# Context products and the grouped attention behind them in one program, with weighing in pairs in the biased attention

## What was changed

- The context stage and the grouped attention become one program without a barrier between them. Tiles of the first are reused by the second: the probabilities lie where the context tiles were, the keys of odd groups where the split context was, the values where query weights and key weights were.
- The keys of the first group are stored as soon as their two units are made. In the last chunk the pieces are loaded before the other keys are stored. The four scans of the last pair but one move behind key units 1, 2, 3 and 5 of the last chunk, and those of the last pair, formerly after the barrier, behind its value blocks 1 to 4.
- GpSimd fills the values' constant columns before the chunks, and the ones for the second group's keys after its value copies. The pieces of the second group's keys are released after 1, 4, 7, 10, 13 and 16 scans of the later sets, where they were released after 5, 10, ... 30 of a count that began with the four scans of the first set.
- ScalarE does one exponential in the last chunk.
- The biased attention keeps four tiles of transposed probabilities instead of two, and weighs two units in one run of matmuls after every even unit's transposes.
- The experts' weights are laid out packed by partition in DRAM, so that one partition's part is one run.

```diff
-def context_products(nc, c):
+def context_and_shared_attention(nc, c):
...
+        wk, wv, wq_once = c.wk, c.wv, c.wq_once
+        qf = c.q_space.rearrange("p (g s) -> p g s", g=GH)
+        ctx_tile = [c.tile_space[:, i * KT * CH:(i + 1) * KT * CH].rearrange("p (k t) -> p k t", k=KT) for i in range(2)]
+        probT = [c.tile_space[:, i * SET * SETW:(i + 1) * SET * SETW].rearrange("p (b s) -> p b s", b=2) for i in range(PT)]
+
+        part_space = sb("ctx_parts_then_keys1", [P, 2 * SPLIT * KT * CH], F32R)
+        ctx_part = [part_space[:, i * SPLIT * KT * CH:(i + 1) * SPLIT * KT * CH].rearrange("p (a k t) -> p a k t", a=SPLIT, k=KT) for i in range(2)]
+        gkeys = [c.gqa_keys, part_space[:, 0:HT]]
+
+        wq_space = sb("gqa_wq_then_v0", [P, KT * NH * QR])
+        wq = wq_space[:, :].rearrange("p (k h q) -> p k h q", k=KT, h=NH)
+        gv = [t[:, 0:2 * NB * VW].rearrange("p (n d) -> p n d", d=VW) for t in (wq_space, c.weights_space)]
+
+        w_space = sb("kv_parts_then_qb", [P, 2 * SPLIT * KT * W], F32R)
+        wk_part, wv_part = (w_space[:, i * SPLIT * KT * W:(i + 1) * SPLIT * KT * W].rearrange("p (a k w) -> p a k w", a=SPLIT, k=KT) for i in range(2))
+        qb = [w_space[:, i * SETW:(i + 1) * SETW] for i in range(2)]
+        kept = [c.weights_space[:, 2 * NB * VW + i * SETW:2 * NB * VW + (i + 1) * SETW] for i in range(2)]
...
         SLOTS = (0, 2, 4, 6)
+        LAST_SLOTS = (1, 2, 3, 4)
+        AT_END = (1, 2, 3, 5)
+        FIRSTS = len(SLOTS) * pairs
         block = ctx.enter_context(nc.Block())
         scan_banks = c.ps[:, RING:RING + 2, 0:HC]
 
@@ -265,21 +339,32 @@
         def unit_bank(ch, u):
             return c.bank((PER * ch + u) % RING)
 
+        def first_scan(i, n):
+            return [(len(SLOTS) * i + n, i, n // SET, n % SET)]
+
+        def scans_after_keys(ch, u):
+
+            return first_scan(pairs - 2, AT_END.index(u)) if ch == n_chunks - 1 and u in AT_END else []
+
         def scans_in(i, par, b):
 
+            if par == 1 and i == pairs - 1:
+                return first_scan(i, LAST_SLOTS.index(b)) if b in LAST_SLOTS else []
             if par == 1 and i > 0 and b in SLOTS:
-                n = SLOTS.index(b)
-                return [(len(SLOTS) * (i - 1) + n, i - 1, n // SET, n % SET)]
+                return first_scan(i - 1, SLOTS.index(b))
             return []
 
...
+            def store_first_keys(i, par):
+                sp.wait_ge(k_low, KU * (2 * i + par) + 2)
+                for part in range(SPLIT):
+                    sp.dma_start(c.k1_dram[part, par, :, i * CH:(i + 1) * CH], keys[par][0:KVA, part, 0, :].bitcast(F32)).then_inc(k1_stored[par], 16)
+
             def store_keys(i, par):
                 sp.wait_ge(k_low, KU * (2 * i + par + 1))
-                for part in range(SPLIT):
-                    sp.dma_start(c.k1_dram[part, par, :, i * CH:(i + 1) * CH], keys[par][0:KVA, part, 0, :].bitcast(F32)).then_inc(k1_stored[par], 16)
...
             sp.wait_ge(ones_set, 1)
             for ch, i, par in chunks():
                 if ch + 2 < n_chunks:
                     load(ch + 2)
+                store_first_keys(i, par)
+                if ch == n_chunks - 1:
+                    load_pieces(i)
                 store_keys(i, par)
                 if par == 0 and i > 0:
                     load_pieces(i - 1)
                 if par == 1:
-                    if i == pairs - 1:
-                        load_pieces(i)
                     store_values(i)
+
+            sp.wait_ge(next_ones_set, 1)
+            for g in range(1, GH):
+                free, free_at, pace = (b_made, SINGLES * GRP // SET * (g - 1), PACE) if g >= 2 else (a_made, 1, 3)
+                for side in range(2):
+                    for rep in range(3):
+                        sp.wait_ge(free, free_at + pace * (3 * side + rep))
+                        sp.dma_start(gkeys[g % 2][SIDE * side + rep * HD:SIDE * side + (rep + 1) * HD, :].bitcast(F32),
+                                     c.k1_dram[rep % SPLIT, side, g * HD:(g + 1) * HD, :]).then_inc(keys_in[g % 2], 16)
+            for par in range(2):
+                sp.wait_ge(c.k2_stored[par], 16 * SPLIT * 2 * KT * (T // CH // 2))
+            sp.wait_ge(c.v_stored, 16 * (T // CH // 2))
+            sp.wait_ge(v1_kept, n_chunks)
+            load_relative(c, sp)
...
+            pool.wait_ge(q_low, 2 * GH)
+            pool.wait_ge(w_low, 2)
+            for g in range(2):
+                pool.memset(gv[g][:, :, HD:VW], 0.0).then_inc(v_set, 1)
+                pool.wait_ge(v_set, 2 * g + 1)
+                pool.memset(gv[g][:, :, HD:VM], 1.0).then_inc(v_set, 1)
             for ch, i, par in chunks():
                 pool.wait_ge(v_kept, BLK * (ch + 1))
                 pool.tensor_copy(c.gqa_v_raw[:, :, par * NB + i * BLK:par * NB + (i + 1) * BLK, :],
                                  vals[:, 0:NKV, par * BLK:(par + 1) * BLK, :]).then_inc(v1_kept, 1)
+
+            for g in range(2):
+                pool.wait_ge(v1_kept, n_chunks)
+                pool.tensor_copy(gv[g][:, :, 0:HD], v_raw[:, g, :, :]).then_inc(v_placed, 1)
+            pool.wait_ge(v_made, BLK * n_chunks)
+            pool.memset(gkeys[1].bitcast(F32), 1.0).then_inc(next_ones_set, 1)
+            for g in range(2, GH):
+                pool.wait_ge(weighed, STEPS * GRP // SET * (g - 1))
+                pool.tensor_copy(gv[g % 2][:, :, 0:HD], v_raw[:, g, :, :]).then_inc(v_placed, 1)
...
+                    for s in scans_after_keys(ch, u):
+                        first(*s)
...
+            pe.wait_ge(v_kept, BLK * n_chunks)
+            pe.wait_ge(scan_maxed, FIRSTS)
+            for i in range(HEADSTART):
+                scan(i)
+            turned_scores(0)
...
+                if ch + 1 == n_chunks:
+                    act.wait_ge(ctx_low, n_chunks)
+                    act.activation(probT[0][:, 0, 0:1], c.eps[:, 0:1], ACT.Exp)
...
+            dve.wait_ge(v_made, BLK * n_chunks)
+            negate(0, None)
...
-    FIRST = [(ch, r, ch * HC, HC) for ch in range(HT // HC - 2, HT // HC) for r in range(SET)]
...
-            sp.wait_ge(ones_set, 1)
-            for g in range(1, GH):
-                free, free_at = (b_made, SINGLES * GRP // SET * (g - 1)) if g >= 2 else (a_made, PACE)
...
-    sp.dma_start(c.moe_w[n % TILES_KEPT].rearrange("p (k n) -> p k n", n=EF if n % 2 == 0 else D), tiled(w)).then_inc(c.moe_in[n % TILES_KEPT], 16)
+    sp.dma_start(c.moe_w[n % TILES_KEPT], w).then_inc(c.moe_in[n % TILES_KEPT], 16)
...
-    return {"gate_w": t["gate_w"], "W1": t["W1"], "b1": t["b1"].reshape(NE, ET, P).transpose(0, 2, 1), "W2": t["W2"], "b2": t["b2"]}
+    def packed(w, tiles):
+        return w.reshape(NE, tiles, P, -1).transpose(0, 2, 1, 3).reshape(NE, P, -1)
+    return {"gate_w": t["gate_w"], "W1": packed(t["W1"], KT), "b1": t["b1"].reshape(NE, ET, P).transpose(0, 2, 1), "W2": packed(t["W2"], ET), "b2": t["b2"]}
...
+    RING = 4
...
-            def weigh(e):
+            def weigh_two(e):
                 h, n = divmod(e, UNITS)
                 if n == 0:
                     pe.wait_ge(v_placed, h + 1)
                     if h >= 2:
                         pe.wait_ge(head_done, h - 1)
-                for u, (b0, b1) in enumerate(cuts):
-                    pe.wait_ge(prob_kept[u], e + 1)
-                    for b in range(b0, b1):
-                        k = n * BLK + b
-                        lane = k % 4
-                        mm = pe.matmul(acc[h % 2][VW * lane:VW * (lane + 1), 0:S], v[h % 2][:, k, :],
-                                       probT[e % 2][:, b, :], start=(k < 4), stop=(k >= NB - 4))
+                for u in range(len(cuts)):
+                    pe.wait_ge(prob_kept[u], e + 2)
+                for j in range(2 * BLK):
+                    k = n * BLK + j
+                    lane = k % 4
+                    mm = pe.matmul(acc[h % 2][VW * lane:VW * (lane + 1), 0:S], v[h % 2][:, k, :],
+                                   probT[(e + j // BLK) % RING][:, j % BLK, :], start=(k < 4), stop=(k >= NB - 4))
                 mm.then_inc(weighed, 1)
 
             def fold(h):
                 pe.wait_ge(acc_kept, h + 1)
                 pe.matmul(acc[h % 2][:, S:S + VM], kept_acc[h % 2][:, :], c.lane_fold[:, :], start=True, stop=True).then_inc(folded, 1)
 
-            pe.wait_ge(v_set, 4)
             for a in range(0, A_LEAD, 2):
                 scores(a)
             for e in range(ALL):
                 if e % 2 == 0 and e + A_LEAD < ALL:
                     scores(e + A_LEAD)
                 turn(e)
-                if e > 0:
-                    weigh(e - 1)
-                if e % UNITS == 1 and e > UNITS:
+                if e % 2 == 0 and e > 0:
+                    weigh_two(e - 2)
+                if e % UNITS == 2 and e > UNITS:
                     fold(e // UNITS - 1)
-            weigh(ALL - 1)
+            weigh_two(ALL - 2)
...
-                if e >= 2:
```

(129 more changed lines are left out.)

264 lines of the change are left out of this document (53 added, 211 removed).

## The program it belongs to

```python
x = x + grouped_attention(norm(x), ctx)        # 16 heads, 4 key/value heads of 16 dims, 12,544 context rows
x = x + relative_attention(norm(x))            # 128 rows, causal
x = x + local_transformer(norm(x))             # 6 layers on 128 rows
# second block
h = norm(x)
s = q(h) @ k(ctx).T / 4 + bias                 # 16 heads x 128 x 12544; bias is 103 MB, read once
z = h + (softmax(s) @ v(ctx)) @ Wo.T ; z = norm(z + ffn(norm(z))) ; x = x + z
x = x + gated_recurrence(norm(x))
x = x + experts(norm(x))                       # 8 experts, 2 chosen per row; all 8 are computed
```

## The kernel as it stood

| | |
|---|---|
| median of 3 runs | 1478.62 us |
| profiled execution, its own time | 1470.64 us |
| span of its trace | 1468.9 us, mean granted clock 0.932 |
| busy over the span | PE 89%, VectorE 64%, ScalarE 58%, GpSimd 8% |
| last chunk: first key matmul, first value matmul | 212.77 us, 220.16 us |
| last scan of the context stage to first scan of the grouped attention | 228.20 to 234.53 us |
| granted clock 240 to 245, 245 to 250 and 250 to 260 us | 0.50, 0.56, 1.00 |
| last piece of the second group's keys, issued | 272.51 us |
| weighing of the biased attention, first and last matmul | 935.3 to 1337.9 us |
| bias, maximum and running score of one unit (VectorE) | 1089 ns x224 |
| copies of the transposed blocks: ScalarE, VectorE | 587 ns, 553 ns |
| exponential of one unit (ScalarE) | 1047 ns |
| experts' first product waiting for another engine | none in the trace; the matmuls of line 1777 waited 0.3 us in all |

### Its profile

One profiled execution on the slowest core, in us unless ns is written; L12 is line 12 of the kernel. 1 busy time (PEld: TensorE's weight loads), 2 busy tenths in 40 slices (PEclk: granted clock), 3 DMA queues, 4 the chain that ended last, 5 costly groups with the idle time before them and its releaser, 6 DMA issues. The chain is left out here.

```text
span 1468.9 us, 30808 instructions
## 1 busy us (share of the span) xinstructions
PE 1314.3 (89%) x11981; PEld 928.8 (63%) x11981; DVE 935.8 (64%) x1899; ACT 849.4 (58%) x1555; POOL 120.1 (8%) x167
## 2 busy tenths in 40 slices
PE   6999997899999864799999995899999999995688
PEld 5888884455555443467665764577777777774578
DVE  6455446689999336555665464788888888872510
ACT  4545543577888832334443451588888888884332
POOL 2000003000000012210111011000000000000100
PEclk9999997789999975799999997799999999997789
DMA  3999986204240031624333308699999999939131
GB/s 112 290 294 301 295 260 156 34 12 56 35 79 2 2 143 66 274 88 160 125 143 134 122 0 328 224 336 365 332 361 327 356 344 348 352 106 313 55 131 46
DMA packets 93055, 275.67 MB, mean 188 GB/s; under 512 B 10044, under 2 KB 62144, under 8 KB 88672
## 3 DMA queue, kind: packets, MB, share of 16 engines
q1 hardware_dynamic: 92928, 273.92, 54.9%
HBM read 228.80 MB, written 45.09 MB: 186 GB/s over the span
## 5 line engine op out<-in xcount | busy, mean ns | idle before, releaser
L678 ACT ACTIVATE gqa_probT<-banks 128x512 f32<-128x512 f32 (+1 forms) x400 | 213.9, 586 | 75.5 <-PE banks L621 75.1
L2158 ACT ACTIVATE biased_scores<-biased_scores,biased_neg_max 128x896 f32<-128x896 f32 x224 | 234.5, 1047 | 24.3 <-DVE biased_neg_max L2195 24.3
L2189 DVE CUSTOM_DVE_ANT_0 biased_scores<-banks,biased_scores 128x896 f32<-128x896 f32 x224 | 243.4, 1089 | 0.4 <-issue 0.4
L688 DVE TENSOR_REDUCE gqa_chunk_max<-banks 128x1 f32<-128x1024 f32 (+2 forms) x186 | 213.7, 1160 | 37.7 <-PE banks L594 33.5
L2110 PE MATMUL banks<-ident,biased_scores 128*128 128x128 f32 x1568 | 222.3, 282 | 0.3
L2110 PEld LDWEIGHTS banks<-ident,biased_scores 128*128 128x128 f32 x1568 | 168.4, 141 | 57.1 <-issue 51.8
L2165 ACT COPY biased_probT<-banks 128x512 f32<-128x512 f32 x224 | 131.4, 587 | 64.6 <-PE banks L2110 64.5
L2124 PE MATMUL banks<-biased_probT,biased_wq_then_v 128*32 128x128 f32 x3136 | 142.7, 280 | 0.0
L2202 DVE COPY biased_probT<-banks 128x384 f32<-128x384 f32 x224 | 123.9, 553 | 15.7 <-PE banks L2110 15.7
L638 PE MATMUL banks<-gqa_probT,gqa_v 128*32 128x256 f32 x1568 | 133.3, 406 | 0.4 <-ACT gqa_kept L669 0.2
L594 PE MATMUL banks<-gqa_keys,gqa_qa 48*128 48x512 f32 (+2 forms) x372 | 96.1, 516 | 14.8 <-PEq L63 5.9
(11 more groups left out here) (329 smaller groups left out, 1732.4 us busy)
## 6 DMA issues: line engine op xcount, KB each, us to landing
biased_scores<-in_bias SPq DMA_DIRECT2D x112, 896.0 KB, 6.5
keys_scratch<-keys_out SPq DMA_DIRECT2D x140, 224.0 KB, 3.8
biased_keys<-keys_scratch SPq DMA_DIRECT2D x16, 1568.0 KB, 9.5
loc_wqkv<-in_loc_Wqkv SPq DMA_DIRECT2D x6, 3072.0 KB, 10.1
biased_scores<-in_moe_W SPq DMA_DIRECT2D x13, 1024.0 KB, 7.6
ctx_tile<-in_ctxT SPq DMA_DIRECT2D x14, 896.0 KB, 6.4
values_scratch<-_then_weights_then_v_raw SPq DMA_DIRECT2D x7, 1792.0 KB, 8.5
_then_weights_then_v_raw<-values_scratch SPq DMA_DIRECT2D x16, 784.0 KB, 8.6
```

Source lines behind the costliest of these rows:

```text
L678: act.activation(probT[n % PT][:, :, :].rearrange("p b s -> p (b s)")[:, 0:wide], c.bank(4 + n % RING)[:, 0:wide], ACT.Exp).then_inc(exped, 1)
L688: dve.tensor_reduce(chunk_max[h % 2][:, r, ch:ch + 1], pair[slot["scan", i] % 2][:, :, 0:wide], AX_XY, ALU.max).then_inc(a_maxed, 1)
L2158: act.activation(region(e), region(e), ACT.Exp, bias=neg_max[h % 2][:, 0:1]).then_inc(exped, 1)
L2189: dve.tensor_tensor_reduce(part, c.ps[:, first:first + 2, 0:HALF_RUN], part, 1.0, LOWEST, ALU.add, ALU.max, unit_max[h % 2][:, n:n + 1]).t ...
```

## Forecast, written ahead of the run

TensorE was taken to bound the three changed stretches, except where it waits, with half clock after long waits. Gains of 4 + 3.5 + 16 + 6 = 29.5 us led from 1478.6 to about 1449; predicted 1450 us, range 1438 to 1466.

## Measured

The kernel now needs 3.1% less time.

The changed kernel takes 1432.27 us (median of 10 runs, 1427.54 to 1451.26) against 1479.78 us (10 runs, 1471.60 to 1499.05). The ratio is 0.9685, 95% interval 0.9639 to 0.973: faster by 3.2%, some 47 us. The profiled execution took 1432.29 us (span 1430.5 us), 38.4 us less than the span before. Single executions of one kernel differ by 24 to 27 us, the longer ones at a lower mean granted clock (0.922 at 1450.20 us against 0.945 at 1432.29 us in the changed kernel), and the ratio leaves out those that lay more than 1.5% above the shortest of their kernel. The profiled execution before (1470.64 us) was among the shortest of its kernel, so the traces differ by less than the medians.

The account below looks back on a forecast made before the run.

Parts of the forecast that it names:

- four gains: Handover 4 us, half clock after it 3.5, second group's keys 16, weighing in pairs of the biased attention 6; sum 29.5.
- The packed experts and their transfers are off the path: no gain.: Experts' weights: the packed layout and its transfers were expected to bring no gain.
- Weighing in pairs: Biased attention: one change between transposes and weighing saved, VectorE's loop soon taking over; 0.05 us per pair, 6 us.
- The handover itself: Last context matmul to first grouped-attention exponential: gain about 4 us, despite a new wait of about 4 us in the last chunk.
- The half clock behind the handover: Start of the grouped attention, until about 249.5 us: half clock costing some 3.5 us was expected to go.
- The second group's keys: Grouped attention, second group's first scan: 4.7 us wait and about 11.5 us of half-clock loss go, 16 us together.
- The strongest way to the other side: Last chunk's new wait drops the clock (12 us lost), pairs cost 34 us more: about 1495 us; slower given 0.03.
- Neither half: First: last chunk's clock drop, about 25 us, alone 1460 us. Second: 112 biased-attention pairs each 0.3 us longer, 34 us.

## Afterwards

### Why the prediction was wrong

It was a sum of four gains, 29.5 us, from 1478.6 to about 1450 us, and the kernel took 1432.3.

**The cause of the measured gain.** The largest part is the earlier release of the second group's keys: with these pieces released late again the changed kernel took 1452.2 us, 20.0 more. Two more parts are shown by undoing them in the changed kernel. With one unit weighed at a time it took 1442.3 us (10.0 more). With the experts' weights unpacked it took 1444.95 us, 12.7 more in the median of four, of which its trace gives 7.1 to the stretch that the layout touches. A fourth, seen in the traces alone, is that the biased attention's first scores no longer wait for GpSimd's fill. In the traces of the two kernels the 38.4 us between them are 12.7 up to the end of the grouped attention, 4.8 from there to the biased attention's first scores, 13.1 in that attention and 7.8 behind it.

**The step that failed: "The packed experts and their transfers are off the path: no gain."** I looked only at the experts, where TensorE waits for no weights, before and after. But SyncE also issues six of their loads just ahead of the barrier behind the biased attention, and the barrier waits for the issuing engine: in eight traces TensorE's next weight load starts 0.9 to 1.0 us after the last issue has ended. The issue took 10.18 us before and 3.00 us packed, TensorE's idle time there fell from 9.39 to 1.59 us, and the stretch by 7.8 us. With the unpacked layout in the changed kernel the issue took 10.57 us and the idle time was 9.06. The Trainium skill, Perfetto Trace Analysis, "What "DMA-bound" means", reads an issuing engine's window as the generation of descriptors and not as the movement of data, and calls for large ones; the trace agrees: the same six loads, laid out as long runs, are issued in 3.00 us.

**Weighing in pairs: the saving was real, its size too small.** I took 0.05 us for each of 112 pairs of units, 6 us, on the ground that VectorE's loop would take over. The kernel with single weighing needs 12.4 us more from the first scores to the last weighing, 0.11 us for each pair, and that kernel too kept four tiles of transposed probabilities, so the extra tiles are not the cause. With one run of weighing matmuls less in each pair, the weight loads stood idle 18.6 us ahead of these runs instead of 37.6. The scores do start right behind VectorE's maximum (0.06 us), but that did not hold the gain at 6 us, and VectorE was busy for only 311 of 350 us.

**The wait ahead of the biased attention was missed.** The removed wait for GpSimd's fill stood in the diff, and the trace before has 5.6 us of waiting of TensorE's matmuls for it. The first scores come 377.3 to 378.3 us behind the grouped attention in the three traces with this wait and 373.5 to 375.7 in the five without it, so it was worth some 3 us.

**The handover itself was right.** I expected about 4 us, after a new wait of about 4 us in the last chunk. The first exponential came 3.75 us earlier (240.50 against 244.25), and the wait was 3.41 us.

**The half clock behind the handover did not go.** I expected to win 3.5 us there. In the changed kernel the clock fell to half near 239 us and came back only near 259, where it had come back at about 249. That is 20 us of half clock, where the kernel before had 15 beside its idle time; by the rate of its matmuls (64 in 10 us at half clock, 116 at full) the 5 us more cost some 2 us, an estimate. With extra matmuls that kept TensorE busy for 4.38 of the 5 us from 235 to 240 (2.79 without them) it still fell near 241, and the kernel took 1434.0 us. Its cause stays open.

**The second group's keys were the largest and surest term.** I took 16 us, 4.7 for the wait and 11.5 for the half clock behind it. Releasing them late in the changed kernel brought a wait of 4.70 us back, half clock with it, and 19.0 us in the trace (20.0 in the median); releasing them early in the old kernel won 13.2 us in the median. The Trainium skill, TensorE: Matmul & The Clock Gate, "HAM oscillation — how this bites in real kernels", says that waits for data between bursts of matmuls drop TensorE to half rate, so that the wait costs more than its length. Here the trace agrees: 4.7 us of wait were followed by some 26 us at a granted clock of 0.50.

**Two errors ran against each other.** Handover, half clock behind it and second group's keys were to bring 23.5 us together; up to the end of the grouped attention the traces show 12.7. With the keys released late the joined program ends that attention 6.3 us later than the kernel before, so part of what the early release brings only makes this good. The shortfall of 10.8 us was hidden by what comes later, where 6 us were expected and 25.7 measured.

**The range** was too narrow on the low side. Two stages that I did not cost (7.8 and 4.8 us) and one costed at less than half its size all moved the time the same way. The medians also differ by some 9 us more than the two profiled executions (47 against 38), because most executions of the kernel before were longer than its profiled one; no single run shows which part of the change that belongs to. The strongest way to the other side was also added up wrong: 1495 us charges 12 us for the clock and 34 for the pairs but still counts the 6 us that the pairs were to bring; without them it is about 1501. Neither half came: behind the new wait the clock was at 0.50 for under 4 us, not 25, and the pairs got shorter.

### What to carry to other kernels

A transfer that nobody waits for can still be on the path through its issue: where a barrier follows a run of DMA issues, count the issuing engine's time (10.18 us for six loads here, 3.00 when each partition's part is one run) and not only the landing. A loading pace tied to a count of other work deserves a look at the last piece: one number, ten scans earlier, was worth 13 us in the old kernel and 20 in the new, three to four times the 4.7 us of wait that it removed, as the half clock behind the wait goes too. And where two short kinds of TensorE work alternate, longer runs of each can save time: a run of 14 weighing matmuls took 0.57 us and one of 28 took 1.00, so one run instead of two saves about 0.14 us, an estimate from these two, of which 0.11 us for each pair of units reached the time.

### What the runs showed of the hardware that was not expected

The granted clock fell to half without a long wait in front of it: near 241 us in the kernel with extra matmuls, after five microseconds in which TensorE was busy for 4.38, and from about 483 and 487 us to the end of the grouped attention at 531 and 537 us in two of the profiled executions (the kernel with the unpacked experts and the old kernel with early keys). In the other six profiled executions the clock stayed at 1.00 in this stretch, with TensorE busy for 8.6 to 10 of every 10 us. In the kernel with the unpacked experts it moved that end by some 14 of the 16.6 us between 514.5 and 531.1. Two executions of one program can thus differ by more than a whole part of this change is worth, and a part is best read from its own stretch of the trace: the biased attention's weighing took 388.3 us in every kernel with pairs, and 402.2 to 402.6 us in every kernel without.
